# Two moves in VectorE's order: the turned tiles of head 14 read two steps sooner, and the first residual behind the loop over gate and up

### Which function is being tuned?

```python
def attn(x):
    q, k, v = (einsum('bsd,dhk->bshk', x, W) + b for W, b in ((Wq, bq), (Wk, bk), (Wv, bv)))
    p = softmax(einsum('bqhk,bshk->bhqs', q, k) / sqrt(64))
    y = x + einsum('bqhk,hkd->bqd', einsum('bhqs,bshk->bqhk', p, v), Wo) + bo
    return layernorm(y, eps=1e-3) * gamma + beta
def ffn(x):                      # integer weights / 127
    return (silu(x @ wg.T) * (x @ wu.T)) @ wd.T
x = x + layernorm(attn(layernorm(x)))
x = x + layernorm(ffn(layernorm(x)))
```

### Which lines change?

VectorE's low_x of a turned tile stands at the step in which TensorE turns it, no longer two steps behind (CHUNK_LAG = 2); chunks keep their lag. The first residual of group g + 1 stands behind the loop over f, no longer at its end of f == 4, so behind the last product hf and the last two cTl. Nothing else is changed.

```diff
                     for kind, a, c, n in items[t - CHUNK_LAG] if t >= CHUNK_LAG else ():
                         if kind == "chunk":
                             high_chunk(a, c)
+                    for kind, a, c, n in items[t]:
                         if kind == "turn":
                             low_x(TURNS + a * DT + c, a, c, ps_aux[:, n % SIDE])
...
                     if f == 2 and chains(g):
                         root_chain(g + 1, 1)
-                    if f == 4 and chains(g):
-                        first_residual(g + 1)
                 if chains(g):
+                    first_residual(g + 1)
                     moments_chain(g + 1, 2, x1[(g + 1) % 3])
                     root_chain(g + 1, 2)
```

### What did one profiled run look like?

One profiled execution on the slowest core, in us unless ns is written; L12 is line 12 of the kernel. 1 busy time (PEld: TensorE's weight loads), 2 busy tenths in 40 slices (PEclk: granted clock), 3 DMA queues, 4 the chain that ended last, 5 costly groups with the idle time before them and its releaser, 6 DMA issues. The chain is left out here.

```text
span 2777.5 us, 83181 instructions
## 1 busy us (share of the span) xinstructions
PE 2679.1 (96%) x34176; PEld 1706.2 (61%) x34176; DVE 2349.5 (85%) x4205; ACT 2437.5 (88%) x4760; POOL 2275.7 (82%) x1919
## 2 busy tenths in 40 slices
PE   6999999999999999999999999999999999889997
PEld 3566666666666666556666666666666666656674
DVE  6888889999989998869888889999999998678775
ACT  5999999999999999889999999999999999856553
POOL 4899999999999998789999999999999999613233
PEclk9999999999999999999999999999999999999998
DMA  4222223111121222132222122221112212221210
GB/s 137 52 60 60 58 55 77 43 35 36 39 43 43 43 43 43 24 91 60 60 58 55 40 49 43 43 43 43 43 43 43 43 41 84 81 77 46 92 54 23
DMA packets 207100, 148.82 MB, mean 54 GB/s; under 512 B 157824, under 2 KB 181632, under 8 KB 206720
## 3 DMA queue, kind: packets, MB, share of 16 engines
q1 hardware_dynamic: 206720, 143.51, 20.8%
HBM read 53.16 MB, written 39.85 MB: 33 GB/s over the span
## 5 line engine op out<-in xcount | busy, mean ns | idle before, releaser
L555 POOL TENSOR_TENSOR p_l<-p_f,p_h 128x512 f16<-128x512 f32 x1536 | 1945.7, 1295 | 84.9 <-ACT p_h L629 81.0
L684 DVE TENSOR_REDUCE mx<-ps_aux 128x1 f32<-128x512 f32 x2048 | 1346.6, 680 | 283.7 <-PE ps_aux L858 270.8
L628 ACT ACTIVATE p_f<-ps_score 128x512 f32<-128x512 f32 x2048 | 1276.9, 626 | 18.8 <-PE ps_score L887 18.6
L629 ACT ACTIVATE p_h<-ps_score 128x512 f16<-128x512 f32 x2048 | 1287.9, 631 | 0.0
L912 PEld LDWEIGHTS ps_ctx<-v_hi_one_lo,p_h 128*128 128x128 f16 x16384 | 880.0, 98 | 245.1 <-POOL p_l L555 1.2
L912 PE MATMUL ps_ctx<-v_hi_one_lo,p_h 128*128 128x65 f16 (+1 forms) x16384 | 908.5, 193 | 1.3 <-POOL p_l L555 1.0
L912 PE MATMUL ps_ctx<-v_hi_one_lo,p_l 128*128 128x65 f16 x8192 | 784.3, 193 | 0.0
L886 PE MATMUL ps_score<-q_hilo,k_hihi 128*128 128x512 f16 x2048 | 776.2, 379 | 4.9 <-ACT p_h L629 3.5
L887 PE MATMUL ps_score<-q_hi_max,k_lo_one 65*128 65x512 f16 x2048 | 778.3, 380 | 0.0
L858 PE MATMUL ps_aux<-k_hihi,q_hilo 128*128 128x512 f16 x2048 | 623.5, 382 | 16.3 <-DVE xTl L763 7.4
L702 DVE TENSOR_TENSOR p_l<-p_f,p_h 128x512 f16<-128x512 f32 x512 | 546.3, 1067 | 18.5 <-ACT p_h L629 18.5
(11 more groups left out here) (188 smaller groups left out, 2156.4 us busy)
## 6 DMA issues: line engine op xcount, KB each, us to landing
v_heads<-v_new SPq DMA_DIRECT2D x64, 288.0 KB, 2.1
v_hi_one_lo<-v_heads SPq DMA_DIRECT2D x32, 576.0 KB, 5.8
heads<-ctx_n SPq DMA_DIRECT2D x128, 128.0 KB, 2.0
x_all<-heads SPq DMA_DIRECT2D x8, 2048.0 KB, 9.2
k_hihi<-hi_st SPq DMA_DIRECT2D x62, 256.0 KB, 4.4
q_hi_max<-hi_st SPq DMA_DIRECT2D x32, 256.0 KB, 3.5
k_lo_one<-lo_st SPq DMA_DIRECT2D x32, 256.0 KB, 4.2
q_hilo<-hi_st SPq DMA_DIRECT2D x31, 256.0 KB, 3.2
```

The costliest lines, as they stand in the source:

```text
L555: nc.gpsimd.tensor_tensor(p_l[:, r], p_f[:, r], p_h[:, r], ALU.subtract).then_inc(lo_pool, 1)
L628: nc.scalar.activation(p_f[:, r], ps_score[:, bank], ACT.Exp, scale=exp_scale)
L629: nc.scalar.activation(p_h[:, r], ps_score[:, bank], ACT.Exp, scale=exp_scale).then_inc(exp_done, 1)
L684: nc.vector.reduce_max(mx[:, blk % 2, tt, ch:ch + 1], ps_aux[:, n % SIDE], AX_X).then_inc(max_read, 1)
```

### How fast was the old version?

| what | value |
|---|---|
| median of 3 runs (lowest to highest) | 2780.82 us (2778.09 to 2781.67) |
| the profiled execution: time, span | 2779.29 us, 2777.5 us |
| PE (TensorE) busy | 2679.1 us, 96% |
| DVE (VectorE) busy | 2349.5 us, 85% |
| ACT (ScalarE) busy | 2437.5 us, 88% |
| POOL (GpSimd) busy | 2275.7 us, 82% |
| granted TensorE clock, mean | 0.993 |
| L763, xTl in head 14 (DVE) | 8 times, median 679 ns |
| L1376, the first residual (DVE) | 8 times, 1211 to 2134 ns, median 2050 |

### What did the forecast say?

The prediction took TensorE, busy for 96% of the span, as the bound, standing still for VectorE in places. From 2780.8 us it took 6 for head 14 and 3.5 for feed forward, 2771.3, and predicted 2771.5 us, range 2767 to 2777.

### What happened to the run time?

| | before | after |
|---|---|---|
| median of 6 runs (lowest to highest) | 2778.78 us (2777.12 to 2781.67) | 2767.55 us (2766.59 to 2771.73) |
| the profiled execution: time, span | 2779.29 us, 2777.5 us | 2771.73 us, 2769.9 us |
| TensorE waits for xTl of head 14 (rows 1) | 7.4 us in 8 | none |
| TensorE waits for cTl ahead of a projection (rows 1) | 10.6 us in 13 | 5.3 us in 2 |
| TensorE waits for xn of the last group (rows 1) | 10.2 us | 10.8 us |

A forecast was written before the change was run, and what follows sets the result against it.

The forecast's parts named there:

- main cause: Head 14: TensorE's eight waits, 7.4 us in all, for low part xTl before refilling a ps_aux bank should go.
- A term: Head 14: 6 of the 7.4 us of waits for xTl counted as saved, as ScalarE sets the pace soon after.
- VectorE would stand for ScalarE: Head 14: VectorE stands 0.4 us for ScalarE and does two maxima 0.7 us later, which their banks can afford.
- the wait that goes: Feed forward, six projecting turns: TensorE's waits for cTl, 5.3 us or 0.89 a turn, go as they come 1.1 us sooner.
- the price of the later norm: Feed forward: the norm behind the residual comes about 1 us later, which eats perhaps 0.2 us a turn.
- The net of 3.5 us for feed forward: Feed forward in all: 3.5 us saved, net of the later norm and the last chained turn's longer wait.
- The last chained turn: Feed forward's last chained turn, where nothing projects: TensorE's 10.2 us wait for xn may grow by up to 1.
- The way to slower: Feed forward: residual's 2.05 us falls into norm wait in seven turns, 14.4 us; head 14's gain lost; 2790 us; slower 0.03.

### Why was the prediction right in time and in its main cause, and where it missed?

The time was forecast at 2771.5 us (2767 to 2777) and came out at 2767.55 us; the saving at 9.3 us against 11.2 (interval of the ratio 0.9951 to 0.9972).

**The main cause holds.** Most of the gain is that TensorE no longer waits in head 14, one of the 32 stages of attention, for a bank of ps_aux, one of the three buffers that turned tiles and row maxima share. The kernel before lost 7.4 us in eight such waits, because VectorE read each turned tile behind two maxima and a difference although ScalarE had its part ready 2.05 to 2.78 us sooner. With the read moved alone, head 14 fell from 82.57 to 75.65 us and the kernel took 2772.12 us against 2779.57. With the read moved but the bank handed back at the old place, the waits were 11.3 us and the head took 86.55 us, in one run. It is the return of the bank that counts, not VectorE's order in itself. The Trainium skill says on its page "Perfetto Trace Analysis", under "Optimization Strategy", that a gap that repeats on the engine that should be saturated can mean that the next tile has no buffer; the trace agrees, with five of the eight waits at 0.77 us, most of them 5.46 us apart.

**A term was too small there.** I took 6 of the 7.4 us as saved, "as ScalarE sets the pace soon after". It did not: 6.89 us went, and in the head's stretch only 0.2 us of TensorE's time is left as a wait for a maximum. That VectorE would stand for ScalarE was right, 1.3 us in four of eight places, and harmless by that same 0.2 us: the maxima behind it had banks to spare.

**Feed forward: the wait that goes was sized right.** In each of the six turns that project the context of a later group (a turn is one of the eight stages of feed forward) TensorE stood 0.89 us for the context's last two low parts cTl, held up by the first residual. The prediction had these cTl and the product hf before them come 1.1 us sooner; in turn 0 hf came 0.97 us sooner, and four of the six turns fell by 0.83 to 0.97 us. With the residual put between hf and these two cTl the turns grew by 0.64 to 0.69 us, so it is the cTl and not the sooner hf that pays.

**The step that failed is the price of the later norm.** The prediction had the norm behind the residual come about 1 us later and eat "perhaps 0.2 a turn". It came no later to speak of. In turn 0 after the change its result xn is there at 2484.75 + 2.08 = 2486.83 us, 24.4 us after the turn's first hf, as before, and TensorE turns to it at 2487.25: no wait. In turns 1 to 5 xn came at most 0.1 us later in the turn. The norm's statistics did start later, by 0.43 us in turn 0, but the residual ahead of them took 0.68 us less than it had, and one step of the norm 0.38 us in place of 0.80.

What ate 1.5 us was something that the prediction had not seen. The load of the next context stands in SyncE's program behind the store of a finished group, which waits for a residual at the end of VectorE's chain. After the change TensorE stood 1.05 and 0.43 us at the start of turns 4 and 5, and went on about 0.1 us after the load had landed. Before the change these loads had landed 1.39 and 0.33 us ahead of it. SyncE issued the one for turn 4 at the same place in its turn in both kernels, 27.7 us after the turn's first hf, while TensorE was through the turn some 0.9 us sooner; and that load took 10.7 us to land where it had taken 9.2. Without these 1.5 us more it would have been in time for turn 4, so a part of the price lies in how long the load took in this execution, and why is open. With the loads ahead of the store both waits went, all of turns 1 to 5 took 40.16 to 40.17 us, and the kernel took 2765.65 us in one run.

The net of 3.5 us for feed forward was so hit by luck, as a price that did not come due was replaced by one that had not been seen: 3.55 us by the stages, 3.3 us by the medians with the residual moved alone (2776.25 against 2779.57, ratio 0.9988, 0.9979 to 0.9997).

**The last chained turn**, the last one that takes a further group through its norms and the first residual, was given up to 1 us of loss. The wait for xn there grew from 10.2 to 10.8 us, and it is 10.8 in all four kernels that move the residual. What that costs the turn is not resolved: it took 37.63 us before, 37.12 to 37.63 in the three kernels with the residual in its old place, and 37.11 to 37.98 in the four with it moved.

**The way to slower** had the residual's 2.05 us fall whole into the wait for the norm in seven turns. Nothing of it came: in the six turns with a projection TensorE never stands for xn, and the residual itself shrank to 1.37 us.

### What carries over to other kernels?

When the busiest engine waits for a buffer at an even beat, compare the time at which the buffer's reader could start with the time at which it does: where the difference is work that others can wait for, move the read ahead of it, and most of the wait can come back, here 6.9 of 7.4 us. A step that ends sooner calls for its next inputs sooner; look at once at the loads of that stage, and at what stands before them in the queue that issues them. A wait with no name in the profile can be a load: add the time from issue to landing to its issue and see whether the engine starts there.

### What did the runs show of the hardware that I had not expected?

The residual, an addition of two tiles in SBUF on VectorE, took 1.21 us in the opening, with GpSimd idle, and 2.05 us in turn 0 of the kernel before, where it began at 2479.88 us, while GpSimd's low half ran until 2480.85. Counting from that end, 1.21 us lead to 2482.06; it ended at 2481.93. After the change it began at 2478.91, GpSimd's low half ended at 2479.19 (timeline of GpSimd in turn 0 of the kernel after), and 2479.19 + 1.21 = 2480.40, where it ended at 2480.28:

```profile
2478.03 1.16 POOL L1301 TENSOR_TENSOR hTl<-hf,hTh 128x512 f16<-128x512 f32 x1
2479.15 2.25 POOL L1286 TENSOR_TENSOR xn<-xn,bo_r 128x512 f32<-128x512 f32 x1
```

In all fourteen places of the two kernels in which the residual begins inside a low half of GpSimd it ends 1.08 us after that low half does. GpSimd's next addition shows the other side: begun at 2479.15 inside the residual it took 2.25 us, where one that no residual met took 1.27 to 1.28. So the two did not slow each other by degrees, one stood until the other was done. It is the same with the step of the norm that took 0.80 us before and 0.38 after: it ended 0.03 us after a low half of GpSimd in both, where the same step took 0.17 in turn 6 of the kernel after, with no GpSimd instruction beside it. The Trainium skill, page "SBUF — State Buffer", section "Who interferes with whom", has it so: a VectorE instruction with two inputs in SBUF contends with a GpSimd instruction that reads SBUF, because the second input comes through the read interface that the two engines share, and the shared pair of ports is an exclusive lock. The trace agrees, within 0.13 us for both ends of the residual. What an instruction of this kind costs hangs on what GpSimd is doing when it starts: 2.05 us in one place, 1.37 in the other.
